# A graph layer and a ternary layer on one core: at most four chunks of weights under way

## The chip, the core and the metric

The kernel runs on one core of one Trainium2 chip. The metric is the device time of one execution in microseconds; "before" is the median of three runs. Where a profile is shown, it is of one execution, taken by the hardware profiler.

## What is computed

The input x has 96 rows (the nodes of a graph) of 1024 features. A layer norm of x goes through six projections with 1024 x 1024 weights in float32 (two in a row for each of query, key and value), then attention with 16 heads over the 96 nodes, whose mask is built from 3072 typed edges, then a seventh projection. The result is added to x. A second layer norm, rounded to whole steps of a scale, goes through a layer with ternary weights, and that too is added. Cut to what matters:

```python
def gnn(xn):
    q = xn @ wq.T + bq;  k = xn @ wk.T + bk;  v = xn @ wv.T + bv
    q2, k2, v2 = heads(q @ wiq.T + biq), heads(k @ wik.T + bik), heads(v @ wiv.T + biv)
    mask = build_mask(src, dst, edge_type, softplus(edge_type_weights))
    attn = softmax(einsum("hnd,hmd->hnm", q2, k2) * scale + mask)
    return rows(einsum("hnm,hmd->hnd", attn, v2)) @ wo.T + bo

def ffn(xn):
    x_int = clip(round(xn / act_scale), -127, 127)
    return (x_int * act_scale) @ (ternary_weight - 1.0).T + bias

x = x + gnn(layernorm(x))
x = x + ffn(layernorm(x))
```

## The kernel before

Activations lie with the features on the partitions, as eight tiles of 128 features by 96 nodes. All weights are cut into chunks of 512 KB (128 x 1024 numbers of 4 bytes). A chunk g holds what one tile of 128 output features needs: chunks 0 to 47 are the six projections (eight each, in the order wq, wiq, wk, wik, wv, wiv), 48 to 55 are wo (`WO` is 48), and 56 to 63 are the ternary weights as int32 (`PROJ` is 56). Each chunk goes to one of 24 places in SBUF (`slots`, `SLOTS = 24`), chunk g to place g % 24, and each place has a semaphore `landed[j]`, which a chunk's transfer raises by 16.

SyncE issues all transfers except one small load of biases, which ScalarE issues. Its whole list is lines 235 to 252:

```python
for h in range(2):
    sp.dma_start(x_t[...], x_turned[...]).then_inc(s_x[h], 16)          # L236
for g in range(PROJ + T):
    if g == 1:
        sp.dma_start(edges_sb[:], edges).then_inc(s_edges, 16)           # L239
    if g == 2:
        sp.dma_start(const_sb[:], const).then_inc(s_const, 16)           # L241
    if g >= SLOTS:
        sp.wait_ge(chunk_done, g - SLOTS + 1)                            # place is free
    if g < PROJ:
        sp.dma_start(slots[...], w_proj[...]).then_inc(landed[...], 16)  # L245
    else:
        sp.dma_start(slots[...], w_ternary[...]).then_inc(landed[...], 16)  # L247
for h in range(2):
    sp.wait_ge(s_fin, 2 * h + 2)
    sp.dma_start(out[...], res[...]).then_inc(s_out, 16)                 # L251
```

So the 64 chunks stand in one queue in the order in which they are used, and from chunk 24 on a chunk is issued only once TensorE has finished with the chunk that lay in its place (`chunk_done`).

TensorE takes the chunks in the same order. `project(g)` (L423) waits for the chunk (`weights_landed`) and for an earlier tile to be read out of PSUM (`evacuated`), then calls `product` (L416) for each of eight input tiles; a call does two matmuls of 64 output features (L419). In the profile a chunk's 16 float32 matmuls stand as 32 records. ScalarE adds the bias and takes the tile out of PSUM (L325).

Between the projections TensorE does other work at fixed places: votes that build the edge mask (L457, after chunks 6, 11, 16 and 21), attention scores (L466, after chunks 32 and 33), turns of the attention weights (L475, after chunks 37, 39, 41 and 43), turns of the values (L482) and the weighted values (L492), from chunk 41 on. VectorE adds the mask to the scores (L715), ScalarE takes exponentials (L340), GpSimd multiplies by the reciprocal of the sum (L300) before the turn. VectorE sums the wo chunks over the features (L738). GpSimd and ScalarE turn the eight ternary chunks into bfloat16 (L307, L384) as they come. Then follow the second layer norm, the ternary products (L565, L581, L586) and the output (L792, L251).

Of the kernel before, what the change touches and what calls it, by code (L numbers as in the profile page):

```python
# [26 lines left out]
PROJ = LAYERS * T  # L27
WO = 6 * T
SLOTS = 24

WAIT_FOR_X = 7
LN_EPS = 1e-5
# [45 lines left out]
def gnn_ffn(nc, x_turned, small, const, edges, w_proj, w_ternary, out):  # L78
    ctx = ExitStack()
    with ctx:  # L80
        def sb(name, shape, dt=F32):
            return ctx.enter_context(nc.sbuf_tensor(name, shape, dt))

        def sem(name):
            return ctx.enter_context(nc.semaphore(name))

        slots = sb("slots", [P, SLOTS, F])
        w_bf = sb("w_bf", [P, T, F], BF16)
# [78 lines left out]
        s_edges = sem("s_edges")  # L167
        landed = [sem(f"landed{j}") for j in range(SLOTS)]
        pool_step = sem("pool_step")
# [63 lines left out]
        @block.sync  # L233
        def _(sp):
            for h in range(2):
                sp.dma_start(x_t[:, 4 * h:4 * h + 4, :], x_turned[:, 4 * h:4 * h + 4, :]).then_inc(s_x[h], 16)  # L236
            for g in range(PROJ + T):
                if g == 1:
                    sp.dma_start(edges_sb[:], edges).then_inc(s_edges, 16)  # L239
                if g == 2:  # L240
                    sp.dma_start(const_sb[:], const).then_inc(s_const, 16)  # L241
                if g >= SLOTS:
                    sp.wait_ge(chunk_done, g - SLOTS + 1)
                if g < PROJ:
                    sp.dma_start(slots[:, g % SLOTS, :], w_proj[g // T, g % T]).then_inc(landed[g % SLOTS], 16)  # L245
                else:
                    sp.dma_start(slots[:, g % SLOTS, :].bitcast(I32),  # L247
                                 w_ternary[g - PROJ]).then_inc(landed[g % SLOTS], 16)
            for h in range(2):
                sp.wait_ge(s_fin, 2 * h + 2)  # L250
                sp.dma_start(out[:, 4 * h:4 * h + 4, :], res[:, 4 * h:4 * h + 4, :]).then_inc(s_out, 16)  # L251
            sp.wait_ge(s_out, 32)
# [583 lines left out]
```

## Time and profile before

| | us |
|---|---|
| median of three runs | 119.82 (119.38 to 120.47) |
| the profiled execution | 119.5 |
| its span, first to last instruction | 117.4 |

Rows of the trace give starts in microseconds from the start of the span. PE is TensorE's matmuls, PEld its weight loads, DVE VectorE, ACT ScalarE, POOL GpSimd; SPq is SyncE's sequencer, which issues transfers. "issue" in a chain or a wait is time in which an engine waited for nothing that the profile shows. Of DMA queues the profile knows a kind: "hardware_dynamic" are the kernel's own transfers, "instruction" are transfers that no line of the kernel issues. The DMA share is the mean over 16 DMA engines.

### The profile page before, as it was taken

The page shows a single profiled execution, that of the slowest core. Times are in us where ns is not written, and L with a number is a line of the kernel's source. Part 1 is how long each engine was busy: PE and PEld are TensorE (multiplying, and loading weights), DVE is VectorE, ACT ScalarE, POOL GpSimd, SP SyncE. Part 2 cuts the span into 40 slices and gives each one's busy share as a digit, 9 for nine tenths or more (in the row PEclk, how much of TensorE's full clock was granted, in tenths as well). Part 3 has the DMA queues.
Part 4 walks back from the last instruction along what each step waited for, and adds up shares of the span by engine and source line. Part 5 has one row for each costly group of instructions (what it writes and reads, how often), then busy time and mean ns, then how long its engine had stood idle before and what let it go on. Part 6 is the DMA issues. An engine that isn't in the chain of part 4 may idle for free.

```text
span 117.4 us, 4743 instructions
## 1 busy us (share of the span) xinstructions
PE 102.2 (87%) x2119; PEld 93.4 (80%) x2119; DVE 57.9 (49%) x148; ACT 41.0 (35%) x119; POOL 20.7 (18%) x33
## 2 busy tenths in 40 slices
PE   6669999789897969697989979999999997996980
PEld 2269999789797959596978979897989897994880
DVE  0580471896504480682002970001889884716862
ACT  5030561613431513322221358662131600792330
POOL 3041036041204900000000023203434000000200
PEclk9999999999999999999999999999999999999998
DMA  3899999999999999999999999999972000000003
GB/s 98 269 331 416 419 410 406 410 403 413 405 406 412 405 406 408 409 405 410 405 410 406 409 409 403 410 408 409 412 316 89 0 6 0 6 0 6 0 6 134
DMA packets 10243, 34.88 MB, mean 297 GB/s; under 512 B 1392, under 2 KB 2032, under 8 KB 10224
## 3 DMA queue, kind: packets, MB, share of 16 engines
q1 hardware_dynamic: 10080, 34.55, 74.7%
q8 instruction: 17, 0.28, 1.0%
q10 hardware_dynamic: 144, 0.04, 0.1%
q14 instruction: 2, 0.02, 0.0%
HBM read 34.18 MB, written 0.39 MB: 295 GB/s over the span
## 4 chain that ended last, share of the span: by engine, by line
PE 73%; issue 8%; DVE 6%; ACT 5%; DMA 4%; SPq 1%; DVEq 0%
PE proj_ps L419 56%; PE mid L419 4%; DMA slots<-in_w_proj 4%; ACT w_bf L384 3%; PE mid L492 2%; PE mid L581 2%; DVE w_sum L738 2%; PE mid L475 2%; PE mid L466 1%; PE turn_ps L482 1%; PE mid L457 1%; PE mid L515 1%; ACT sq L389 1%; DVE res L792 1%; SPq L236 1%
## 5 line engine op out<-in xcount | busy, mean ns | idle before, releaser
L419 PE MATMUL proj_ps<-act_t,slots 128*64 128x96 f32 x768 | 35.0, 247 | 3.6 <-issue 3.5
L419 PEld LDWEIGHTS proj_ps<-act_t,slots 128*64 128x64 f32 x768 | 32.9, 137 | 4.8 <-issue 4.6
L419 PE MATMUL proj_ps<-xn_t,slots 128*64 128x96 f32 x512 | 24.2, 248 | 3.2 <-issue 3.1
L419 PEld LDWEIGHTS proj_ps<-xn_t,slots 128*64 128x64 f32 x512 | 22.1, 137 | 4.6 <-issue 4.1
L651 DVE COPY_PREDICATED winner<-att 96x384 f32<-96x384 uint32 x12 | 9.0, 749 | 9.1 <-ACT att L333 8.3
L325 ACT ACTIVATE qk<-proj_ps,small_sb 128x96 f32<-128x96 f32 x16 | 5.4, 340 | 18.5 <-PE proj_ps L419 18.5
L325 ACT ACTIVATE act_t<-proj_ps,small_sb 128x96 f32<-128x96 f32 x16 | 5.4, 340 | 17.4 <-PE proj_ps L419 17.4
L300 POOL TENSOR_TENSOR att<-att,rsm 96x384 f32<-96x384 f32 x4 | 3.3, 823 | 35.8 <-DVE rsm L725 35.8
L738 DVE TENSOR_REDUCE w_sum<-slots 128x8 f32<-128x1024 f32 x8 | 9.6, 1209 | 0.0
L419 PE MATMUL proj_ps<-x_centred,slots 128*64 128x96 f32 x128 | 7.7, 291 | 1.2 <-DMA slots<-in_w_proj 1.2
L281 POOL TENSOR_TENSOR src_hot<-src_is,vote_w 128x576 bf16<-128x576 bf16 x4 | 4.9, 1214 | 21.9 <-DVE src_is L641 21.9
L419 PEld LDWEIGHTS proj_ps<-x_centred,slots 128*64 128x64 f32 x128 | 7.2, 171 | 1.6 <-DMA slots<-in_w_proj 1.5
L419 PE MATMUL proj_ps<-out_t,slots 128*64 128x96 f32 x160 | 7.3, 246 | 0.0
L715 DVE SCALAR_TENSOR_TENSOR att<-mid,mask 96x384 f32<-96x384 f32 x4 | 2.2, 549 | 10.2 <-PE mid L466 10.1
L419 PEld LDWEIGHTS proj_ps<-out_t,slots 128*64 128x64 f32 x160 | 6.8, 137 | 0.0
L325 ACT ACTIVATE v_t<-proj_ps,small_sb 128x96 f32<-128x96 f32 x8 | 2.7, 340 | 10.3 <-PE proj_ps L419 10.3
L340 ACT ACTIVATE att<-att,neg_max 96x96 f32<-96x96 f32 x16 | 5.8, 362 | 0.0
L419 PE MATMUL mid<-x_centred,slots 128*64 128x96 f32 x128 | 5.6, 246 | 0.0
L419 PEld LDWEIGHTS mid<-x_centred,slots 128*64 128x64 f32 x128 | 5.4, 137 | 0.0
L307 POOL TENSOR_SCALAR w_bf<-slots 128x1024 bf16<-128x1024 int32 x4 | 4.2, 1043 | 6.6 <-DMA slots<-in_w_ternary 6.6
L389 ACT ACTIVATE sq<-y 128x96 f32<-128x96 f32 x8 | 2.2, 275 | 8.7 <-DVE y L764 8.6
L725 DVE RECIPROCAL rsm<-ssm 96x4 f32<-96x4 f32 x4 | 0.7, 171 | 9.1 <-ACT att L340 9.1
(121 smaller groups left out, 122.8 us busy)
## 6 DMA issues: line engine op xcount, KB each, us to landing
slots<-in_w_proj SPq DMA_DIRECT2D x56, 512.0 KB, 15.6
slots<-in_w_ternary SPq DMA_DIRECT2D x8, 512.0 KB, 15.9
x_t<-in_x_turned SPq DMA_DIRECT2D x2, 192.0 KB, 2.6
out<-res SPq DMA_DIRECT2D x2, 192.0 KB, 1.9
const_sb<-in_const SPq DMA_DIRECT2D x1, 160.5 KB, 5.9
edges_sb<-in_edges SPq DMA_DIRECT2D x1, 36.0 KB, 4.9
small_sb<-in_small ACTq DMA_DIRECT2D x1, 34.5 KB, 2.8
```

The source lines that it names most:

```text
L281: nc.gpsimd.tensor_tensor(src_hot[:], src_is[:], vote_w[:, i * VC:(i + 1) * VC].unsqueeze(2).to_broadcast([P, VC, N]), ALU.mult).then_inc( ...
L300: nc.gpsimd.tensor_tensor(att[:, heads, :], att[:, heads, :], rsm[:, heads].unsqueeze(2).to_broadcast([N, HG, N]), ALU.mult).then_inc(s_at ...
L307: nc.gpsimd.tensor_scalar(w_bf[:, j, :], slots[:, g % SLOTS, :].bitcast(I32), -1.0, 1.0, ALU.add, ALU.mult).then_inc(wbf_pool, 1)
L325: nc.scalar.activation(dst, proj_ps[:, g % 2, 0:N], ACT.Identity, bias=column(BIAS + g)).then_inc(evacuated, 1)
L340: last = nc.scalar.activation(att[:, a, :], att[:, a, :], ACT.Exp, bias=neg_max[:, a:a + 1], accum_out=ssm[:, a:a + 1])
L384: nc.scalar.activation(w_bf[:, j, :], slots[:, g % SLOTS, :].bitcast(I32), ACT.Copy, bias=-1.0).then_inc(wbf_act, 1)
L389: nc.scalar.activation(sq[:, o, :], y[:, o, :], ACT.Square).then_inc(squares, 1)
L419: mm = nc.tensor.matmul(bank[c:c + D, :], slots[:, g % SLOTS, k * P + c:k * P + c + D], operand[:, k, :], start=(k == 0), stop=(k == T - 1))
L475: mm = nc.tensor.transpose(mid[0:N, g, i * N:(i + 1) * N], att[:, g * HG + i, :], ident[0:N, 0:N])
L492: mm = nc.tensor.matmul(mid[D * par:D * par + D, 2 * (u % 2), 0:N], v2[:, h * D:(h + 1) * D], att_t[:, a, :], start=True, stop=True)
L651: nc.vector.copy_predicated(winner[:], new.bitcast(U32), new).then_inc(votes_kept, 1)
L738: nc.vector.tensor_reduce(w_sum[:, j, :], slots[:, g % SLOTS, :].rearrange("p (k o) -> p k o", k=T), AX.X, ALU.add).then_inc(sums, 1)
```

## The change

Before chunk g is issued, from chunk 4 on, SyncE waits until chunk g - 4 has landed. The wait stands ahead of the one for a free place, which stays.

```diff
@@ -27,6 +27,7 @@
 SLOTS = 24
+IN_FLIGHT = 4
@@ -239,6 +240,8 @@
                 if g == 2:
                     sp.dma_start(const_sb[:], const).then_inc(s_const, 16)
+                if g >= IN_FLIGHT:
+                    sp.wait_ge(landed[(g - IN_FLIGHT) % SLOTS], 16 * ((g - IN_FLIGHT) // SLOTS + 1))
                 if g >= SLOTS:
                     sp.wait_ge(chunk_done, g - SLOTS + 1)
```

## Rows read from the trace of the kernel before

**Rows 1.** page: TensorE's busy line; granted clock and DMA in 40 slices of 2.93 us
```profile
PE 102.2 (87%) x2119; PEld 93.4 (80%) x2119; DVE 57.9 (49%) x148; ACT 41.0 (35%) x119; POOL 20.7 (18%) x33
...
PEclk9999999999999999999999999999999999999998
DMA  3899999999999999999999999999972000000003
```

**Rows 2.** waits: who waited for what, us in total, times, longest
```profile
DVE att L715 <- PE mid L466: 10.1, 1, 10.1
...
PEld proj_ps L419 <- issue: 8.7, 11, 1.3
...
PEld proj_ps L419 <- DMA slots<-in_w_proj: 1.5, 1, 1.5
```

**Rows 3.** chain in order of time: start us, us, what (records)
```profile
1.63 5.16 DMA slots<-in_w_proj
...
18.70 4.11 PE proj_ps L419 x96
22.81 1.20 issue
24.02 2.86 PE proj_ps L419 x64
...
29.56 0.55 issue
...
35.61 0.67 issue
36.27 5.49 PE proj_ps L419 x126
41.77 1.08 issue
...
48.39 1.00 issue
...
54.89 0.79 issue
...
61.18 0.67 issue
...
68.02 0.67 issue
...
72.38 0.47 PE mid L475 x4
...
81.17 0.09 issue
```

**Rows 4.** stretch 20 to 85 us: busy us by engine, granted clock, DMA share, GB/s
```profile
20.00:85.00 65.00, 58.18 (x1272) 54.22 (x1269) 28.76 (x74) 23.32 (x80) 11.54 (x11) 1.00 1.03 408
```

**Rows 5.** DMA queues, 0.1 us from 27.7 us: packets begun, MB, share of 16 engines
```profile
q8 instruction: 1, 0.02, 68.5%
```

**Rows 6.** DMA queues, 0.1 us from 85.0 us: packets begun, MB, share of 16 engines
```profile
q8 instruction: 1, 0.02, 64.1%
```

**Rows 7.** DMA queues, 0.1 us from 88.7 us: packets begun, MB, share of 16 engines
```profile
q8 instruction: 1, 0.02, 63.3%
```

**Rows 8.** DMA issues on the page: times, KB each, median us to landing
```profile
slots<-in_w_proj SPq DMA_DIRECT2D x56, 512.0 KB, 15.6
...
x_t<-in_x_turned SPq DMA_DIRECT2D x2, 192.0 KB, 2.6
out<-res SPq DMA_DIRECT2D x2, 192.0 KB, 1.9
```

**Rows 9.** DMA issues, only chunk 7's: KB, us from issue to landing
```profile
slots<-in_w_proj SPq DMA_DIRECT2D x1, 512.0 KB, 10.6
```

**Rows 10.** SyncE in order of time, only chunk 7's issue: start us, us
```profile
7.21 0.71 SPq L245 DMA_DIRECT2D slots<-in_w_proj  x1
```

**Rows 11.** GpSimd in order of time, 69 to 71 us: start us, us, [idle before]
```profile
69.69 0.82 POOL L300 TENSOR_TENSOR att<-att,rsm 96x384 f32<-96x384 f32 x1 [28.72 <-DVE rsm L725]
```

## The prediction

> **What bounds the kernel now.** The page's busy times come first: TensorE is busy 87% of the span, its granted clock is full in nearly every slice, and the DMA engines are full from the third slice to the twenty-ninth [rows 1]. Two full resources, so the waits must say which one the end hangs on. Of TensorE's waits on the weight chunks, one shows as a wait for a DMA, 1.5 us, for chunk 0; 8.7 us in 11 times stand under "issue", that is, the profile sees nothing it waited for [rows 2]. The chain of waits in order of time places the bulk of them: from 22.81 us on it is TensorE's projections, broken by a gap roughly every 6 us [rows 3]. The eight gaps from 22.81 to 68.02 are 1.20 + 0.55 + 0.67 + 1.08 + 1.00 + 0.79 + 0.67 + 0.67 = 6.63 us.
>
> What are they? They come after a fixed amount of work: 126 matmul records (with as many weight loads) stand between the gap that ends at 36.27 and the one at 41.77 [rows 3], and a chunk is 32 records, so the gaps cut chunks in two; a missing chunk would hold PE at a chunk's first record. Beside them runs the queue of kind "instruction": one packet of 0.02 MB starts at 27.7 us [rows 5], and the gap that this could end is the one at 29.56. I read this as TensorE's instruction stream arriving in blocks of some 252 instructions, the next block being asked for when the last one is entered. The cycle then has three parts: block entered at 24.02 (end of a gap), packet starts at 27.7 (3.7 us later), packet lasts 68.5% of 16 engines' 0.1 us = 1.1 us [rows 5], and PE goes on at 29.56 + 0.55 = 30.11, 1.3 us after its end. 3.7 + 1.1 + 1.3 = 6.1 us, against 5.5 us that PE needs for a block [rows 3]: the difference is the gap.
>
> **Why the packet waits 3.7 us** is what this change hangs on. At 81.26 (end of the 0.09 us gap) a block is entered and its packet starts at 85.0: 3.7 us again [rows 3, 6]. The next packet starts at 88.7 [rows 7]; its block cannot have been entered before 81.26 + 5.5 = 86.8, so it waited 2.0 us at most. Between the two the weights ran out: the DMA row falls from 9 to 7 and 2 tenths in the slices from 85 to 91 us [rows 1]. So of 3.7 us some 1.7 us or more goes away without a weight backlog. A chunk is issued 15.6 us before it lands (median) [rows 8], and 524,288 bytes at 408 GB/s [rows 4] take 1.285 us, so 15.6 / 1.285 = 12 chunks stand queued.
>
> **The change part by part.**
> *The wait itself.* SyncE now waits for chunk g-4 before it issues chunk g. Queued behind that wait on SyncE are later chunks only; edges and constants are issued before g = 4, and the two output transfers wait for the end of the kernel anyway. 60 such waits are added, none on an engine that computes. What can go wrong is that the transfers run dry. When g-4 has landed, three chunks are still under way: 3 x 1.285 = 3.86 us of work. The fixed part of a transfer, issue to landing without the bytes, is 2.6 - 0.47 = 2.1 us from x's load (196,608 bytes at 408 GB/s are 0.47 us) or 1.9 - 0.47 = 1.4 us from the output [rows 8]. So 1.7 to 2.4 us of weights still lie ahead when the new chunk's bytes can start: transfers stay full, and chunks land at the pace they do now. Upper bound from the slowest issue-to-landing with a short queue, chunk 0's 5.16 us [rows 3]: four chunks in 5.16 us is 1.29 us each, no different from 1.285. Cost: 0. The cover is thin only early: chunk 7 is issued at 7.21 and lands 10.6 us later at 17.8, and PE starts it at 18.70 [rows 3, 9, 10], 0.9 us to spare; later gaps widen that.
>
> *The fetches.* An instruction packet meets what its DMA engine has queued. Now that is never less than the 1.7 us or more found above. With the change it is 1.7 to 2.4 us plus up to one chunk (1.285) on the engine that is last, so 1.7 to 3.7; on an engine that is ahead by the 1.1 us of one earlier fetch it is 0.6 to 2.6. Most fetches will go to an engine that is ahead, if fetches go round the engines (the trace does not name the engine). Idle part of the wait: 3.7 less the 2.6 us that I take for the backlog's share (at least 1.7, at most 3.7; 2.6 is a choice between, as a DMA engine that already committed two chunks, 2 x 1.285, would give) = 1.1 us. A cycle is then 1.1 + backlog + 1.1 + 1.3 = 3.5 + backlog, and there is no gap while the backlog met is under 2.0 us. Over 0.6 to 2.6, even odds each tenth, that is 70% of the fetches; the other 30% leave 0.3 us on average, 0.1 us per fetch. Taking 0.2 us for engines that are last now and then: 8 x 0.2 = 1.6 us stay of 6.63, and 5.0 us go. Ends: 6.6 us go (all gaps), or 0 (the packet waits as long behind 3 chunks as behind 12). A loss has no place in this part: less lies ahead of a packet, never more.
>
> A rule speaks against this. The Trainium skill ("DMA: Bandwidth & Descriptors", section on queues, rings and completion order) says that each DMA engine goes round its queues packet by packet, so a second queue waits for the packet in service and not for the depth of the first; by it nothing would change (119.5). The packet starting 3.7 us after the block was entered is compatible with a long packet ahead as well as with a committed backlog, so the trace does not refute it. The skill also says ("Runtime: NRT & Kernel Launch", section on instruction fetch mechanics) that crossing from one 16 KiB block of instructions to the next is mostly hidden; here it shows, with 6.63 us.
>
> *What is late next.* PE would reach chunks earlier by what has been saved so far. Chunk landings come every 1.285 us; PE's records take 5.49 / 126 x 32 = 1.39 us a chunk [rows 3], plus votes and scores, so PE keeps falling behind the landings and no wait for a chunk appears. Attention: the first scaled attention piece is ready at 69.69 + 0.82 = 70.51 and PE turns it at 72.38 [rows 3, 11]; if the 0.67 us gap at 68.02 goes, 1.2 us are left. VectorE waits 10.1 us for the scores [rows 2], so it follows up to that. The stages after the last projection chunk hang on PE and VectorE and shift as a whole.
>
> **Sum.** The profiled execution took 119.5 us (span 117.4 and 2.1 around it), 0.3 under the median of the runs, 119.82. 119.5 - 5.0 = 114.5 us.
>
> **Rivals.**
> *A: the fetches wait as before.* The window leaves each DMA engine with some weights at all times, and a packet of the other queue may wait for a fixed share of a busy engine, whatever lies behind. For it: the wait was as long at 85.0, when the weights had begun to run out, as at 27.7 with 12 chunks queued. Against: the fall to 2.0 or less at 88.7, though that is with the engine idle. Time 119.5, within 1%. One per cent (1.2 us) is about what a measurement of this kernel tells from no change.
> *B: the window is too short (slower).* If a chunk needs longer from issue to landing than four transfers, its pace is a quarter of that time. Place: chunks 4 to 21, where PE has the least to spare. At T us from issue to landing the pace is T/4, and every chunk from 4 on adds T/4 - 1.285 to the lateness. Chunk 10 lands now at 17.8 + 3 x 1.285 = 21.7 (chunk 7 at 17.8), and PE has it at 24.02 (three chunks of 32 records follow 18.70) [rows 3]: seven such additions cost from T = 6.5 on. At T = 7, a pace of 1.75, chunk 21 would land at 17.8 + 14 x 1.285 + 18 x 0.465 = 44.2; PE starts it at about 41.5 (counted at 32 records a chunk from 24.02), which gives 119.5 + 2.7 = 122.2. For it: chunk 0's 5.16 us is not far from 6.5. Against: that one had x's load ahead of it, and x alone needed 2.6.
> *C: all gaps go.* Fetches meet less than 2.0 us of weights everywhere: 119.5 - 6.6 = 112.9. It is the forecast's far end, with its sign.
>
> **How the numbers follow.** Forecast and C together 0.65 (0.50 and 0.15), A 0.25, B 0.10. Faster by over 1%: 0.65; within 1%: 0.25; slower by over 1%: 0.10. The range runs from 112.5 (C and the spread of runs) to 120.0 (A and the offset to the median); B and a little of each end are left out, under 2 in 10. The forecast's own range is 112.9 to 117.
>
> **What would show it.** Issue to landing of a weight chunk falls from 15.6 to about 5 us; GB/s between 20 and 85 us stays near 408; the chain's gaps of 0.5 to 1.2 us go or fall under 0.3; instruction packets start 2 to 3 us after a block is entered; the last attention stages come about 5 us earlier, with the stretch behind them unchanged in length. Wrong if the gaps stay at 0.6 to 1.2 with the queue at 5 us (A), or if GB/s falls under 330 and TensorE waits for chunks (B).

## The result and the profile after

The changed kernel takes 114.31 us (median of four runs, 113.35 to 115.21) against 119.88 for the kernel before (four runs): ratio 0.947, 95% interval 0.941 to 0.953. The ratio compares the faster executions of each kernel (113.35 to 113.75 us of the changed one), so it is a little under 114.31 / 119.88 = 0.954. In a second measurement (e9 below) the ratio is 0.961 (0.953 to 0.969). The forecast was 114.5. The profiled execution took 115.15 us, span 113.0; in it TensorE's granted clock fell near the end (0.70 on average from 101.7 to 107.4 us, after TensorE had stood still for 2.2 us), so the end of the kernel is read below from e9, the same kernel with the clock full there (1.00 from 90 to 109.8 us). Lines of the changed kernel stand three later: L419 is L422.

The page after, its slices of 2.82 us and the weights' issues:

```profile
PEclk9999999999999999999999999999999999995898
DMA  3899999899999999999999999989998999400003
GB/s 93 247 404 413 415 391 307 255 278 384 394 312 349 409 404 338 381 378 380 394 383 342 342 378 406 336 323 364 396 371 310 396 354 394 171 6 0 0 6 139
...
DMA 84%; PE 7%; SPq 3%; issue 2%; ACT 1%; DVE 1%; DVEq 0%
...
slots<-in_w_proj SPq DMA_DIRECT2D x56, 512.0 KB, 5.8
slots<-in_w_ternary SPq DMA_DIRECT2D x8, 512.0 KB, 5.9
```

Issue to landing fell from 15.6 us to 5.8 [rows 8], as the edit says it must. The rate, flat at 408 before [rows 4], now dips to between 255 and 349 in eleven of the slices. "DMA 84%" in the chain is to be read with care: the last thing that ended late was the last ternary chunk, and from it the chain goes back over SyncE's waits, landing by landing, to the start. It says that chunk 63 was on the path, not that TensorE stood still for 84% of the time. The waits after say what it did stand still for:

```profile
POOL w_bf L310 <- DMA slots<-in_w_ternary: 20.6, 4, 15.2
...
PEld proj_ps L422 <- issue: 1.9, 4, 0.9
...
PEld proj_ps L422 <- DMA slots<-in_w_proj: 1.6, 2, 1.4
...
ACT w_bf L387 <- DMA slots<-in_w_ternary: 1.2, 1, 1.2
```

The 8.7 us under "issue" of [rows 2] are 1.9. In TensorE's order of time, the gaps left among the projections are two, and there is one new small wait, for GpSimd's votes:

```profile
25.68 0.47 PE L460 MATMUL mid<-dst_hot,src_hot 64*96 64x96 bf16 x12 [0.43 <-POOL src_hot L284]
...
45.26 10.02 PE L422 MATMUL proj_ps<-act_t,slots 128*64 128x96 f32 x236 [0.46 <-issue]
...
56.63 0.88 PE L422 MATMUL proj_ps<-xn_t,slots 128*64 128x96 f32 x16 [0.68 <-issue]
...
88.41 1.49 PE L422 MATMUL mid<-out_t,slots 128*64 128x96 f32 x32
```

The gaps that are left stand where gaps stood before: 851 and 1103 records into TensorE's work, which are block entries in both kernels. The instruction queue in the 0.1 us from 48.0, then from 60.4, shows the packets of these two blocks:

```profile
q8 instruction: 1, 0.02, 59.0%
```

```profile
q8 instruction: 1, 0.02, 63.6%
```

The block entered at 45.26 gets its packet 2.7 us later and the one entered at 56.63 gets it 3.8 us later, where the wait was 3.7 to 4.4 us in the kernel before. So with four chunks the wait is shorter, but much of it is still there.

The last row of TensorE's order of time is chunk 50, with which the stretch behind attention begins. The same row of the kernel before:

```profile
95.15 1.49 PE L419 MATMUL mid<-out_t,slots 128*64 128x96 f32 x32
...
113.70 1.39 DVE L792 SCALAR_TENSOR_TENSOR res<-mid,scl,base 128x192 f32<-128x192 f32 x4 [1.01 <-PE mid L586]
```

So 6.7 us were saved by chunk 50. Of that the end gives some back. In e9, with the clock full there, chunk 50 starts at 90.26 (4.9 us saved) and the output at 109.86 (3.8 saved):

```profile
90.26 1.49 PE L422 MATMUL mid<-out_t,slots 128*64 128x96 f32 x32
...
100.54 1.06 ACT L387 ACTIVATE w_bf<-slots 128x1024 bf16<-128x1024 int32 x1 [0.95 <-DMA slots<-in_w_ternary]
...
102.98 0.39 PE L558 MATMUL turn_ps<-part,all_mean 128*64 128x96 f32 x4 [1.92 <-DVE part L771]
...
109.86 1.39 DVE L795 SCALAR_TENSOR_TENSOR res<-mid,scl,base 128x192 f32<-128x192 f32 x4 [1.01 <-PE mid L589]
```

The 1.1 us between the two are the 0.95 us that ScalarE waits for the last ternary chunk, with VectorE's sum (L771) and TensorE behind it.

### The profile page after: what moved, and what is told of

It is laid out like the page before. It is cut to its first block, busy times and chain, and to the rows that moved or that the text cites. A ratio compares the mean times of both kernels' runs of the same rounds, so it can differ in the third digit from the quotient of the medians.

```text
span 113.0 us, 4783 instructions
## 1 busy us (share of the span) xinstructions
PE 102.0 (90%) x2119; PEld 93.9 (83%) x2119; DVE 57.7 (51%) x148; ACT 41.0 (36%) x119; POOL 20.9 (18%) x33
## 4 chain that ended last, share of the span: by engine, by line
DMA 84%; PE 7%; SPq 3%; issue 2%; ACT 1%; DVE 1%; DVEq 0%
DMA slots<-in_w_proj 74%; DMA slots<-in_w_ternary 10%; PE mid L568 4%; PE mid L584 2%; SPq L248 1%; DVE res L795 1%; ACT w_bf L387 1%; PE turn_ps L558 1%; SPq L237 1%; ACT sq L392 0%; SPq L242 0%; SPq L240 0%; DVEq L81 0%; DVE y L767 0%; PE mid L589 0%
## 5 line engine op out<-in xcount | busy, mean ns | idle before, releaser
L422 PE MATMUL proj_ps<-act_t,slots 128*64 128x96 f32 x768 | 34.1, 247 | 0.5 <-issue 0.5
L422 PEld LDWEIGHTS proj_ps<-act_t,slots 128*64 128x64 f32 x768 | 32.4, 137 | 1.3 <-issue 0.8
L422 PE MATMUL proj_ps<-xn_t,slots 128*64 128x96 f32 x512 | 23.4, 248 | 0.7 <-issue 0.7
L422 PEld LDWEIGHTS proj_ps<-xn_t,slots 128*64 128x64 f32 x512 | 21.9, 137 | 1.6 <-issue 1.1
L422 PE MATMUL proj_ps<-x_centred,slots 128*64 128x96 f32 x128 | 7.5, 287 | 1.1 <-DMA slots<-in_w_proj 1.1
L422 PEld LDWEIGHTS proj_ps<-x_centred,slots 128*64 128x64 f32 x128 | 7.0, 167 | 1.5 <-DMA slots<-in_w_proj 1.4
L422 PE MATMUL proj_ps<-out_t,slots 128*64 128x96 f32 x160 | 7.3, 246 | 0.0
L422 PEld LDWEIGHTS proj_ps<-out_t,slots 128*64 128x64 f32 x160 | 6.8, 137 | 0.0
L422 PE MATMUL mid<-x_centred,slots 128*64 128x96 f32 x128 | 5.6, 246 | 0.0
L422 PEld LDWEIGHTS mid<-x_centred,slots 128*64 128x64 f32 x128 | 5.4, 137 | 0.0
```

Source lines behind the costliest of these rows:

```text
L422: mm = nc.tensor.matmul(bank[c:c + D, :], slots[:, g % SLOTS, k * P + c:k * P + c + D], operand[:, k, :], start=(k == 0), stop=(k == T - 1))
```

## The experiments

Theory: TensorE's instructions come in blocks, and a block's packet waits behind the weights that its DMA engine holds; with four chunks under way there is less of them. (The trace doesn't name the DMA engine of a packet, so that part is inferred.) Rivals: the wait is for the packet in service, or grows evenly with the depth; the gaps cost what they cost whatever is queued; the gain is in the end of the kernel.

**The gaps are instructions (e5, e8).**

e5 leaves out the transfers from chunk 24 on; every later use of a place multiplies the weights that lie there. The waits of VectorE, ScalarE and GpSimd change in the same way as TensorE's.

```diff
                 if g >= SLOTS:
-                    sp.wait_ge(chunk_done, g - SLOTS + 1)
+                    continue
...
-                pe.wait_ge(landed[g % SLOTS], 16 * (g // SLOTS + 1))
+                pe.wait_ge(landed[g % SLOTS], 16)
```

> The kernel before, with the transfers of chunks 24 to 63 left out: TensorE multiplies the first 24 chunks again in their places, so the output is of other weights, the work of every engine the same. The weights' traffic ends near 40 us. Theory (the gaps are TensorE's instructions waiting behind weights): gaps of 0.5 to 1.2 us until about 40 us as before, none after; instruction packets then start about 1.1 us after a block is entered; 119.4 less the gaps from 41 us on (4.2 us): 115 to 115.5. Rival (the gaps are a cost of a block's change in itself): gaps to the end, 119.

113.5 us in one execution, against a median of 119.65 for the kernel before and 115 to 115.5 expected. TensorE in order of time, and the instruction queue in the 0.1 us from 42.1:

```profile
36.66 6.66 PE L419 MATMUL proj_ps<-xn_t,slots 128*64 128x96 f32 x156 [0.65 <-issue]
43.24 0.47 PE L457 MATMUL mid<-dst_hot,src_hot 64*96 64x96 bf16 x12
43.64 2.86 PE L419 MATMUL proj_ps<-xn_t,slots 128*64 128x96 f32 x64
46.33 10.73 PE L419 MATMUL proj_ps<-act_t,slots 128*64 128x96 f32 x256
```

```profile
q8 instruction: 1, 0.02, 70.9%
```

The last gap is the one ending at 36.66; 156 and 256 records then run through several blocks without one, and packets still come. So a change of block costs nothing in itself, and the rival falls. The next block, 126 records on, is entered at 41.9, and its packet starts 0.2 us later; in the eight blocks entered from there on the packet starts between 0.2 us before the entry and 0.4 us after it. I had expected 1.1 us: without weights nearly the whole wait is gone. The saving is larger than the gaps it removes: seven gaps of [rows 3] and after, 1.08 + 1.00 + 0.79 + 0.67 + 0.67 + 0.10 + 0.09 = 4.4 us, are gone, but chunk 50 starts at 89.06, 6.1 us earlier. A chunk without a gap takes 1.32 us, 126 records 5.2, where the block of [rows 3] shows 5.49: the last record before a gap stays on the page for its whole 0.25 us, which otherwise lies under the next ones. A gap costs about 0.3 us more than it shows.

e8 keeps the deep queue and halves the number of instructions of a chunk.

```diff
-                for c in range(0, P, D):
-                    mm = nc.tensor.matmul(bank[c:c + D, :], slots[:, g % SLOTS, k * P + c:k * P + c + D], ...)
+                mm = nc.tensor.matmul(bank[:, :], slots[:, g % SLOTS, k * P:k * P + P], ...)
```

> The kernel before, without the wait; a product is one matmul of 128 output features in place of two of 64, so a chunk has half of the instructions. Theory: a block of instructions then covers 8 chunks, about 11 us at the present pace, longer than the 6.1 us that a packet takes from request to use, and no gap is left with 12 chunks queued; 113 if a chunk's matmuls take as long as before (1.32 us), more if the wide ones are slower. Rival (the gaps hang on time or on the weights, not on the number of instructions): a gap every 6 us as before.

e8 takes 135.14 us, ratio 1.124 (1.114 to 1.134). Groups of instructions (busy us, mean ns | idle before):

```profile
L418 PE MATMUL proj_ps<-act_t,slots 128*128 128x96 f32 x384 | 44.9, 276 | 0.0
L418 PEld LDWEIGHTS proj_ps<-act_t,slots 128*128 128x128 f32 x384 | 43.6, 192 | 0.6
```

No gaps are left with the deep queue, as the theory wants; but 384 records are 24 chunks, so a chunk takes 44.9 / 24 = 1.87 us in place of 1.32, which costs more than the gaps did. The rival, a gap every 6 us whatever the instructions, falls. The slower matmul lengthens a block's time too, so this run alone would not part the number of instructions from the time of a block; e5 carries the point.

**The depth (e1, e2, e7) and the size of a packet (e4).** The first three are one number each:

```diff
-IN_FLIGHT = 4
+IN_FLIGHT = 6        # e1; 5 in e2, 3 in e7
```

> IN_FLIGHT = 6 in place of 4, nothing else. Theory (an instruction packet waits behind the weights that its DMA engine has committed, up to about 2.6 us, and four chunks keep less than that on many engines): with six chunks 2.6 us more lie ahead, so the packets wait 3.7 us again as with 12, most of the gaps of 0.5 to 1.2 us in the projections are back (4 to 6.6 us in all), the transfers run at 400 GB/s or more between 20 and 85 us, and the time is 117 to 119.5. Rival (the wait grows evenly with the depth, six being half of twelve): gaps of about 3 us in all, 116. Rival (neither: the gain is not in the fetches): 114 as with four.

> IN_FLIGHT = 5. Theory: between the two. Transfers lose less to each instruction packet than with four (361 GB/s there), 385 to 405; some gaps come back, 1 to 4 us in all: 113 to 117. If the lost transfer rate is what limits the kernel with four, this is faster than with four; if the gaps are, slower.

> IN_FLIGHT = 3, to measure the fixed part of a transfer under load: each chunk takes a third of its time from issue to landing. If the fixed part is 1.4 to 2.1 us as x's load and the output suggest, two chunks ahead (2.57 us) still cover it: pace 1.3, about 113. If it is about 3 us, as the transfer rate lost with four chunks suggests, the pace is (3 + 1.285) / 3 = 1.43 us without instruction packets and 1.6 with them; TensorE then waits for chunks from chunk 4 to the scores, no gaps are left under 'issue', the last chunk lands past 105 us and the time is 119 to 124.

| chunks under way | issue to landing, us | GB/s, 20 to 85 us | packet's wait, mean, us | weight loads' wait under "issue", us | time |
|---|---|---|---|---|---|
| 3 (e7) | 5.1 | 299 | 1.3 | none listed | 132.58 us, one execution |
| 4 (changed kernel; e9) | 5.8; 6.0 | 361; 356 | 3.2; 3.5 | 1.9; 2.9 | ratio 0.947; 0.961 |
| 5 (e2) | 6.4 | 403 | 3.4 | 4.9 | ratio 0.974 (0.962 to 0.986) |
| 6 (e1) | 7.7 | 407 | 4.0 | 9.6 | ratio 0.999 (0.993 to 1.004) |
| 12 (before) | 15.6 | 408 | 3.9 | 8.7 | 1 |

The packet's wait is the time from a block's entry to the start of its packet, over the eight blocks of 126 records that begin with the one entered at 24.02 in the kernel before.

Six is as bad as twelve, gap by gap (1.09, 0.55, 0.67, 1.08 at 23.06, 29.70, 35.74, 41.90 in e1's chain). So the wait does not grow with the depth beyond six. With five and with four it is 0.4 to 0.7 us shorter, and that is enough for many blocks: a block of 126 records without a gap takes 5.2 us, the work between some blocks comes on top, and the gaps were of 0.5 to 1.2 us. Only with three does most of the wait go, and there the rate goes with it. How much of the shorter wait with four is due to the shorter queue, and how much to the thinner traffic (361 GB/s), these runs do not part; five chunks, at nearly the full rate, have about half of the gaps, all but one of 0.09 us before 50 us. e7 was priced too low: three chunks bring 299 GB/s, and TensorE waits for chunks:

```profile
PEld proj_ps L422 <- DMA slots<-in_w_proj: 11.8, 13, 2.0
...
DVE w_sum L741 <- DMA slots<-in_w_proj: 7.8, 2, 7.2
```

A chunk's pace is 5.1 / 3 = 1.70 us there, over the 1.6 that I expected, and the wo chunks come late for VectorE's sums as well. TensorE's granted clock was 0.5 in two slices of that execution, so not all of its 132.58 us are the transfers'.

e4 is the kernel before with each chunk in two transfers of half of each row:

```diff
-                if g < PROJ:
-                    sp.dma_start(slots[:, g % SLOTS, :], w_proj[g // T, g % T]).then_inc(landed[g % SLOTS], 16)
+                for b in range(0, F, W):
+                    if g < PROJ:
+                        sp.dma_start(slots[:, g % SLOTS, b:b + W], w_proj[g // T, g % T][:, b:b + W]).then_inc(landed[g % SLOTS], 16)
```

> The kernel before, without the wait, each chunk issued as two transfers of 64 rows' worth of columns (512 of the 1024 numbers of each partition, 256 KB), so that a packet of weights on a DMA engine is half as long in time. Theory (committed weights in time or bytes): instruction packets still wait about 3.7 us while 12 transfers of 256 KB, 7.7 us of work, are queued; the gaps stay, 119 to 120. Rival (the instruction packet waits for a fixed number of packets or descriptors of the other queue): its wait falls by about 1.3 us, the gaps go, 113 to 115.

(The transfers split each row's columns; "64 rows' worth" there is a slip.) 120.83 us in one execution, 9.5 us under "issue" for the weight loads in 11 times, against 8.7 in 11; instruction packets wait 3.9 to 4.6 us. Half the descriptors' size and half a chunk per transfer do not shorten the wait, so it is not for a fixed number of transfers or descriptors. A half lands 8.9 us after its issue and the rate is 387 GB/s, so 6.6 chunks' worth of weights are under way: by the table, enough for the full wait.

**Where the gain lies (e6, e3).**

```diff
-                if g >= IN_FLIGHT:
+                if g >= 36:                    # e6
+                if IN_FLIGHT <= g < 46:        # e3
```

> The wait with IN_FLIGHT = 4 from chunk 36 on alone. It takes until about 55 us for the 12 queued chunks ahead to land. Theory: of the gaps, those at 61 and 68 us go (0.7 us each), the six before stay; transfers are slower in the last third, but the last chunk still lands ahead of ScalarE's use of it: 118 to 118.8. Rival (the gain comes from the end of the kernel or from SyncE's list as such): 114 to 116.

115.75 us, ratio 0.963 (0.958 to 0.969): the rival's number, so the place decides. TensorE, then SyncE (five issues), then the instruction queue in the 0.1 us from 50.7:

```profile
49.66 4.51 PE L422 MATMUL proj_ps<-act_t,slots 128*64 128x96 f32 x104 [1.00 <-issue]
```

```profile
34.01 16.24 SPq L248 DMA_DIRECT2D slots<-in_w_proj  x5
```

```profile
q8 instruction: 1, 0.02, 83.2%
```

I had the wait start too late. Chunk 36 waits for chunk 32, which lands at 49.9; SyncE stands still until then, while the queue runs down from twelve chunks to three. All gaps before 49.66 are there, all after it are gone (in the chain of waits the projections run through 268 records without one). The block entered at 49.66 gets its packet 1.1 us later, at 50.8, where it was 3.7 us with the deep queue [rows 3, 5]; in the next six blocks the wait is 1.4 to 2.8 us. At chunk 50 the gain is 3.5 us (91.61), for three large gaps and two small, 2.3 us as shown and 0.3 more each. Gains come where gaps go; the rival falls although its number was the nearer one.

> The wait with IN_FLIGHT = 4 for chunks 4 to 45 alone; from 46 on SyncE issues as before. Theory: with the window the last ternary chunk lands at 98.9 and ScalarE waits 1.2 us for it; the gaps that the window removes lie before chunk 42, so opening it from 46 on gives none of them back, the last chunk lands near 96.4, ScalarE does not wait, TensorE idles 1 us less ahead of the second layer norm's sums, and the granted clock stays full there. 1.2 us faster than with four where the clock was full, more where it fell: 111.5 to 112.8. Rival (the stages behind attention hang on something else): 113.4 to 114.3, as with four.

114.08 us, ratio 0.954 (0.947 to 0.961). The end does what was expected: ScalarE does not wait, TensorE idles 0.86 us ahead of L558 as before. The time does not follow: it is in the rival's range, and the ratio lies between the two measured for the changed kernel. Its chain has TensorE gaps of 0.26, 1.28 and 0.24 between 39 and 52 us, more than the profile of the changed kernel, in the part that is the same in both, and one of 0.37 at 75 us, after the queue was opened. The gaps that are left with four chunks thus differ from execution to execution, by as much as the 1.2 us that the end gains; whether e3 is the better kernel stays open.

**Finer steps (e9, e10, e11).** A chunk as two transfers of every other row, with a semaphore for each half; eight halves are as many bytes as four chunks.

```diff
+                for b in range(2):
+                    before = 2 * g + b - IN_FLIGHT
+                    if before >= 0:
+                        sp.wait_ge(landed[before % 2][before // 2 % SLOTS], 16 * (before // 2 // SLOTS + 1))
+                    rows = slice(b, P, 2)
...
+                        sp.dma_start(slots[rows, g % SLOTS, :], w_proj[g // T, g % T][rows]).then_inc(landed[b][g % SLOTS], 16)
```

> The changed kernel once more, timed beside e10 and e11 on one chip: 113.3 to 115.3.

> Each chunk as two transfers of every other row (64 rows of 4 KB each, 256 KB), and a half is issued when the eighth half ahead of it has landed: as many bytes under way as with four chunks, but the place of a landed half is taken up after half a chunk. Theory (with four chunks the transfers run dry after an instruction packet, since a landed chunk is replaced only when three are left, 3.86 us less the fixed part; the instruction packets wait behind at most four chunks less the fixed part): now seven halves are left, 4.5 us, so the transfers lose less, 375 to 400 GB/s against 361 between 20 and 85 us, the most that lies ahead of an instruction packet stays, the gaps stay few (1 to 3 us in all), the last chunk lands near 94 and ScalarE no longer waits for it: 111.5 to 113.5. Rival (more transfers cost what the finer steps give): 114 to 117.

> As e10 with seven halves under way. Six are left when one has landed, 3.86 us as with four chunks, and the most that lies ahead of an instruction packet is half a chunk less than with four. Theory: transfers as with four chunks (350 to 375 GB/s), gaps under 1 us in all, the last chunk lands at 97 to 100: 112.5 to 114.5.

e9: 115.38 us, ratio 0.961, just over what I expected. e10: 117.98, ratio 0.983 (0.979 to 0.988); e11: 122.03, ratio 1.018 (1.009 to 1.026). The rival holds, and e10 is even over its range: finer steps with the same bytes are slower than four whole chunks, and with fewer bytes slower than the kernel before. The rates are 339 and 338 GB/s, where I expected 375 to 400 and 350 to 375. The traces show where the time goes: SyncE takes 0.59 us (median) to issue a half in e10, 0.33 us to issue a whole chunk in the changed kernel. The 128 issues of e10 fill 83.5 of the 98.3 us from the first to the last of them, and SyncE waits only 4.2 us for landings (64 us in the changed kernel). So issuing, not the number under way, sets the pace there; why such an issue takes longer is not shown.

## Why the prediction was right, and where it was not

*Blocks of instructions, late behind weights:* right, and now shown by taking the weights away (e5) and by thinning them (e6, 1.1 to 2.8 us in place of 3.7). That [rows 7] showed the queue empty left it open whether a short queue would do; it does.

*The fetches' wait, 1.1 us idle and 0.6 to 2.6 us of weights:* mis-sized, though the direction was right. Without weights the wait is 0.2 us, not 1.1 (e5), so nearly all of the 3.7 us was weights, the far end of what I allowed. With four chunks the packets still wait 3.2 to 3.5 us on average, where my terms give 1.7 to 3.7 with most below 3.1. The gaps went because little had to go: a packet itself is also a little shorter with four chunks, about 0.95 us in place of 1.08, and in blocks that hold votes or scores besides their 126 records there is more work to cover the rest.

*The packet-by-packet rule (rival A):* the rule of the Trainium skill ("DMA: Bandwidth & Descriptors", queues, rings and completion order) would have the depth not matter and the size of a packet matter. Here neither holds, if a packet there is a fixed number of descriptors: five chunks against six is 0.974 against 0.999, and halves leave 9.5 us of waits. What is right of it is that beyond some amount depth does not matter: six chunks and twelve are the same. Up to six, what is queued counts.

*"Transfers stay full. Cost: 0":* wrong, the step that failed. I put the fixed part of a transfer at 1.4 to 2.1 us from x's load and the output, and so saw 1.7 to 2.4 us of weights in reserve with four chunks. Measured: 361 GB/s in place of 408; only with five (403) and six (407) is the rate nearly whole. The rows for x and the output are of transfers at the start and the end of the kernel, with no long stream of weights around them; a chunk counts as landed with the last of its 16 DMA engines, and what an instruction packet adds to one engine, the next issue waits for. That last link is argued, not shown. The bound by chunk 0's 5.16 us (1.29 us a chunk) fails for the same reason: the measured 5.8 us over four chunks are 1.45 us each, and chunk 63 lands at 98.9 where it landed at 91.0.

*"The stages after the last projection chunk shift as a whole":* wrong for that reason. The slack of the ternary chunks, large before, is used up, and ScalarE's wait of 0.95 to 1.2 us is the new one.

*The sum:* 5.0 us for 6.63 us of gaps, 1.6 staying. As shown, 1.14 us stayed (0.46 + 0.68) in the profile after. But each gap was worth 0.3 us more than its row, about 9 us in all (6.63 + 8 x 0.3), and by chunk 50 the saving was 6.7 us in that execution and 4.9 in e9. The end took 1.1 us back in e9. Errors of opposite sign, a gap priced 0.3 us short on one side, an end priced at nothing and a wait priced too short on the other, brought the forecast close to 114.31; that much is luck.

*Rival B (window too short):* did not come with four, and came with three: 132.58 us in one execution, over 10% slower. Four chunks lie at the edge between two losses.

## What to carry to other kernels

Deep prefetch is not free when an engine has a long stream of instructions: look for gaps after an equal number of records that cut across the tiles, and for packets of the "instruction" queue that end about 1.3 us before the gaps do. The cure is a number of transfers under way at which the rate has only just begun to fall, found by trying neighbours (here 3: far slower, 4: best, 5: about half the gain, 6: none). Count the packets' waits in the changed kernel too: a gap that is gone does not say that its wait is gone. What it costs in rate shows up at the far end of the queue, at the last transfer, so follow that one to its user.

## What the runs showed of the hardware that was not expected

Float32 matmuls of 64 output features take 1.32 us a chunk where those of 128 take 1.87 (e8). An instruction packet lasts 0.9 to 1.4 us in most cases, with and without other traffic (2.4 us the longest in the changed kernel, at 17.5); its start moves far more, from about the block's entry without weights (e5) to 4.4 us after it with twelve chunks queued. The rate of 512 KB transfers by the number under way is 299, 361, 403, 407 and 408 GB/s for 3, 4, 5, 6 and 12.
